# Two expert layers from float32 matmuls to three float32r passes

### What is the reference?

```python
mod = (silu(c) @ wmod).reshape(2, 6, 1, -1)          # sa, ca, ga, sb, cb, gb
h = layernorm(x) * (1 + ca) + sa
x = x + ga * attention(h)                            # l2-normed q and k, softmax, @ Wout, layernorm
h = layernorm(x) * (1 + cb) + sb
logits = h @ router_w.T                              # 8 experts, top 2, softmax over the two
gate, up = split(h @ w1[e].T)                        # w1: 8 x 352 x 256
y = sum over the two experts of weight * ((silu(gate) * up) @ w2[e].T)   # w2: 8 x 256 x 176
x = x + gb * y
```

### What was edited?

The products of `up` (hT with w1) and `down` (aT with w2) become three float32r matmuls each: high by high, high by low, low by high. The high part of the weights is what a transfer from memory into a float32r tile leaves; for the low part ScalarE writes the negated high part, and a transfer that adds into its destination brings the weights once more from memory. hT and aT are split by a copy on ScalarE and a subtraction on VectorE. All transfers of expert weights are now issued from GpSimd, among its root jobs. Buffers are laid over one another anew to make room, and the tables that place the jobs from the first step on are changed, with the PSUM banks.

```diff
-POOL_ORDER = ["a0", "a1", "q00", "a2", "k0", "q01", "k1", "k2", "q10", "k3", "q11", "k4", "q20", "q21", "q30", "q31", "c0", "d0", "c1", "d1"]
-ROOTS = [name for name in POOL_ORDER if name[0] != "q"]
+POOL_ORDER = ["a0", "a1", "q00", "a2", "k0", "q01", "k1", "k2", "q10", "k3", "q11", "k4", "q20", "q21", "q30", "q31", "wh0", "wh1", "c0", "wl0",
+              "wh2", "vh", "d0", "wl1", "wh3", "wl2", "wl3", "vl", "c1", "d1"]
+ROOTS = [name for name in POOL_ORDER if name[0] in "akcd"]
...
-PE_MID = {4: ["qp21"], 9: ["wo00", "wo01"], 14: ["wo03", "qp30"], 15: ["qp31"], 17: ["wo10"], 18: ["z11", "wo11"], 20: ["qt30", "wo12"],
-          25: ["z20", "z21"], 26: ["ht0", "wo20", "lg0"], 27: ["wo21"], 30: ["up0"]}
-PE_AT = {0: ["kt4", "qp20"], 7: ["qt20"], 8: ["z00"], 10: ["z01", "qt21"], 13: ["wo02"], 16: ["z10"], 20: ["wo13"], 21: ["qt31"], 28: ["wo22"],
-         30: ["wo23"],
-         32: ["z30", "z31", "wo30", "wo31", "wo32", "wo33", "up1", "up2", "at00", "up3", "down00", "ht1", "at01", "lg1", "up4", "up5", "at02", "down01", "down02", "at10", "up6", "up7", "at11", "down10", "at12", "down11", "down12"]}
+PE_MID = {2: ["qp21"], 9: ["wo00", "wo01"], 10: ["qt21", "wo02"], 13: ["qp30"], 17: ["wo10", "qp31", "z11"], 18: ["wo11"], 19: ["wo12", "wo13"],
+          21: ["qt30", "qt31"], 25: ["wo20", "z21"], 26: ["lg0"], 28: ["wo22"], 29: ["wo23"]}
+PE_AT = {0: ["kt4", "qp20"], 6: ["qt20"], 8: ["z00", "z01"], 12: ["wo03"], 16: ["z10"], 24: ["z20"], 25: ["ht0"], 26: ["wo21"], 30: ["up0"],
+         32: ["z30", "z31", "wo30", "wo31", "wo32", "wo33", "up1", "up2", "at00", "up3", "down00", "ht1", "lg1", "at01", "up4", "up5", "at02", "down01", "up6", "at10", "down02", "up7", "at11", "down10", "at12", "down11", "down12"]}
 
 ACT_START = ["gw", "xt0", "xt1", "xg0", "za2", "qp00", "xt2", "kv0", "qp01", "kv1", "xg1", "za3", "vh0", "kv2", "za4", "xt3", "qp10", "vh1", "xt4",
              "kv3", "qt00", "qt01", "kt0", "qp11", "kv4", "qt10", "vh2", "vh3", "mod1", "mod2", "kt1", "kt2", "qt11", "kt3", "vh4"]
-ACT_MID = {1: ["kt4"], 12: ["qt21"], 15: ["qp30"], 17: ["oc1"], 22: ["qt31"], 26: ["ht0"]}
-ACT_AT = {3: ["qp20"], 5: ["qp21"], 8: ["qt20", "oc0"], 16: ["qp31"], 20: ["qt30"], 25: ["oc2"], 26: ["ex0"]}
-ACT_END = ["oc3", "silu0", "silu1", "silu2", "at00", "ht1", "silu3", "ex1", "at01", "silu4", "silu5", "at02", "at10", "silu6", "silu7", "at11",
-           "at12"]
+ACT_MID = {7: ["qp21"], 8: ["qt20"], 14: ["qp30"], 17: ["oc1"], 18: ["qp31"], 22: ["wn1"], 25: ["oc2"], 27: ["ex0"]}
+ACT_AT = {0: ["kt4"], 2: ["qp20"], 8: ["oc0"], 10: ["qt21"], 21: ["wn0", "qt30", "qt31"], 25: ["ht0", "hh0"], 29: ["vn", "wn2"]}
+ACT_END = ["oc3", "wn3", "silu0", "silu1", "silu2", "at00", "silu3", "ht1", "hh1", "ex1", "at01", "silu4", "silu5", "at02", "silu6", "at10", "silu7",
+           "at11", "at12"]
...
-DVE_END = ["wo23", "z30", "z31", "wo30", "wo31", "wo32", "gated0", "wo33", ">c1", "gated1", "<c1", "x1", ">d1", "gated2", "<d1", "m1", "gated3",
-           "lg1", "rw1", "gated4", "gated5", "out0", "gated6", "gated7", "out1"]
+DVE_MID = {2: ["rows"], 4: ["qs20"], 10: ["qt21"], 20: [">c0"], 21: ["x0", "qt30"], 26: ["wo21"]}
+DVE_AT = {7: ["qt20", "qs21", "z00", "z01"], 8: ["wo00", "wo01"], 11: ["wo02", "wo03"], 16: ["qs30", "z10", "wo10"], 17: ["z11"],
+          18: ["qs31", "wo11"], 19: ["wo12", "wo13"], 20: ["<c0"], 21: ["qt31"], 23: [">d0"], 24: ["z20", "<d0", "m0", "wo20", "z21"], 25: ["lg0"],
+          26: ["rw0"], 27: ["wo22"], 29: ["hl0"]}
+DVE_END = ["wo23", "z30", "z31", "wo30", "wo31", "wo32", "wo33", "gated0", ">c1", "gated1", "<c1", "x1", ">d1", "at00", "<d1", "m1", "gated2", "hl1",
+           "lg1", "gated3", "rw1", "at01", "gated4", "at02", "gated5", "gated6", "at10", "gated7", "at11", "at12", "out0", "out1"]
...
+        (wq_sb, xT), (act, aT, aT_lo, o_sb) = over(
+            (("wq_sb", [P, 4, KC, BANK], F32), ("xT", [P, KC, N], F32)),
+            (("act", [P, TILES, ROWS], F32), ("aT", [P, RT, P], F32R), ("aT_lo", [P, RT, P], F32R), ("o_sb", [P, TILES, D], F32)))
+        sb("keep_queries", [P, 4 * KC * BANK + KC * N])
+        (x_rest, z, kn, wmod_sb, _, wkv_sb, wkv_centred, silu_rows, mean_of), (w1_hi, w1_lo) = over(
+            (("x_rest", [P, KT - TILES, D], F32), ("z", [P, KT, D], F32), ("kn", [P, KT, DH], F32), ("wmod_sb", [P, 3, KC, BANK], F32),
+             ("keep_early", [P, KC * N], F32), ("wkv_sb", [P, KC, 2 * DH], F32), ("wkv_centred", [P, KC, 2 * DH], F32),
+             ("silu_rows", [P, KC, P], F32), ("mean_of", [P, P], F32)),
+            (("w1_hi", [P, 4, KC, 2, 2 * INNER], F32R), ("w1_lo", [P, 4, KC, 2, 2 * INNER], F32R)))
+        sb("keep_w1", [P, 2 * 4 * PIECE])
+        (q_squares, qn, xg), (w2_hi, w2_lo) = over(
+            (("q_squares", [P, 2, 4, DH], F32), ("qn", [P, GH, DH], F32), ("xg", [P, KC, TILES * P], F32)),
+            (("w2_hi", [P, RT, D], F32R), ("w2_lo", [P, RT, D], F32R)))
+        sb("keep_w2", [P, 2 * RT * D])
+        silu = sb("silu", [P, 2, 2, INNER])
...
-            for job in ("xt4", "kt4", "mod1", "mod2"):
-                sp.wait_ge(ready(job), nth(job))
-            for i in range(4):
-                sp.dma_start(w1_sb[:, i, :, :, :].rearrange("p k e f -> p (k e f)"), w1[i, :, :]).then_inc(dma_w1[i], 16)
-            sp.dma_start(w2_sb[:, :, :].rearrange("p r f -> p (r f)"), w2).then_inc(dma_w2, 16)
...
+            def load_w1_high(i):
+                if i == 0:
+
+                    for job in ("xt4", "kt4", "kv4", "vr4", "mod1", "mod2"):
+                        pool.wait_ge(ready(job), nth(job))
+                pool.dma_start(w1_piece(HI, i), w1[i, :, :]).then_inc(dma_w1_hi[i], 16)
+
+            def load_w1_low(i):
+                pool.wait_ge(w1_negated, i + 1)
+                pool.dma_start(w1_piece(LO, i), w1[i, :, :], accum_op=ALU.add).then_inc(dma_w1_lo[i], 16)
+
+            def load_w2_high():
+                pool.wait_ge(ready("qt31"), nth("qt31"))
+                pool.dma_start(w2_hi[:, :, :].rearrange("p r f -> p (r f)"), w2).then_inc(dma_w2_hi, 16)
+
+            def load_w2_low():
+                pool.wait_ge(w2_negated, 1)
+                for a, b in ((0, 6), (6, RT)):
+                    pool.dma_start(w2_lo[:, a:b, :].rearrange("p r f -> p (r f)"), w2[:, a * D:b * D], accum_op=ALU.add).then_inc(dma_w2_lo, 16)
+
             for name in POOL_ORDER:
-                if name[0] == "q":
+                if name == "vh":
+                    load_w2_high()
+                elif name == "vl":
+                    load_w2_low()
+                elif name[:2] == "wh":
+                    load_w1_high(int(name[2]))
+                elif name[:2] == "wl":
+                    load_w1_low(int(name[2]))
...
+            def negate_w1(i):
+
+                act_e.wait_ge(dma_w1_hi[i], 16)
+                nc.scalar.activation(w1_lo[:, i, :, :, :].rearrange("p k e f -> p (k e f)"),
+                                     w1_hi[:, i, :, :, :].rearrange("p k e f -> p (k e f)").bitcast(F32), ACT.Copy, scale=-1.0).then_inc(w1_negated, 1)
...
-                    whole(job, aT[:, r, :].rearrange("p r q -> p (r q)"))
+                    high_part(job, aT[:, r, :].rearrange("p r q -> p (r q)"))
...
+                elif job == "vn":
+                    act_e.wait_ge(dma_w2_hi, 16)
+                    nc.scalar.activation(w2_lo[:, :, :].rearrange("p r f -> p (r f)"), w2_hi[:, :, :].rearrange("p r f -> p (r f)").bitcast(F32),
+                                         ACT.Copy, scale=-1.0).then_inc(w2_negated, 1)
+                elif job[:2] == "wn":
+                    negate_w1(int(job[2]))
+                elif job[:2] == "hh":
+                    t = int(job[2])
+                    act_e.wait_ge(free(f"ht{t}"), nth(f"ht{t}"))
+                    nc.scalar.copy(hT_hi[:, t, :, :].rearrange("p k q -> p (k q)"), hT[:, t, :, :].rearrange("p k q -> p (k q)")).then_inc(h_high, 1)
...
+                elif kind == "hl":
+                    t = int(n)
+                    dve.wait_ge(h_high, t + 1)
+                    nc.vector.tensor_tensor(hT_lo[:, t, :, :], hT[:, t, :, :], hT_hi[:, t, :, :], ALU.subtract).then_inc(h_low, 1)
+                elif kind == "at":
+                    r = slice(4 * int(n[1]), min(4 * int(n[1]) + 4, RT))
+                    low_part(job, aT_lo[:, r, :].rearrange("p r q -> p (r q)"), aT[:, r, :].rearrange("p r q -> p (r q)"))
...
-                pe.wait_ge(dma_w1[i], 16)
-                pe.wait_ge(free(f"ht{t}"), nth(f"ht{t}"))
+                pe.wait_ge(dma_w1_lo[i], 16)
+                pe.wait_ge(h_low, t + 1)
                 for e in range(2):
                     for k in range(KC):
-                        mm = pe.matmul(pS[n % 2][:, e, 0:2 * INNER], hT[:, t, k, :], w1_sb[:, i, k, e, :], start=(k == 0), stop=(k == KC - 1))
+                        for q, (h_part, w_part) in enumerate(((hT_hi, w1_hi), (hT_hi, w1_lo), (hT_lo, w1_hi))):
```

(43 more changed lines are left out.)

### Where does the old version spend its time?

One profiled execution on the slowest core, in us unless ns is written; L12 is line 12 of the kernel. 1 busy time (PEld: TensorE's weight loads), 2 busy tenths in 40 slices (PEclk: granted clock), 3 DMA queues, 4 the chain that ended last, 5 costly groups with the idle time before them and its releaser, 6 DMA issues.

```text
span 191.9 us, 2501 instructions; the slowest of 8 cores (189.5 to 191.9 us)
## 1 busy us (share of the span) xinstructions
PE 183.2 (95%) x806; PEld 137.9 (72%) x806; DVE 146.4 (76%) x313; ACT 107.7 (56%) x220; POOL 34.5 (18%) x66
## 2 busy tenths in 40 slices
PE   6989699999999999999999999999999989999993
PEld 3565558577868788886688888688877856777682
DVE  2457657968988989998658998999999988852311
ACT  3156867697967576574866556672856050273230
POOL 0113836600367000000760002030000001100000
PEclk9999999999999999999999999999999999999999
DMA  3997781006990000000000000000000000000000
GB/s 90 266 323 214 268 314 51 0 0 212 282 388 24 0 0 3 2 0 0 0 2 3 0 0 0 0 0 3 0 0 2 0 0 0 3 0 0 27 0 27
DMA packets 4124, 12.03 MB, mean 63 GB/s; under 512 B 400, under 2 KB 1936, under 8 KB 3984
## 3 DMA queue, kind: packets, MB, share of 16 engines
q1 hardware_dynamic: 4112, 11.88, 19.1%
HBM read 11.61 MB, written 0.26 MB: 62 GB/s over the span
## 4 chain that ended last, share of the span: by engine, by line
PE 53%; DVE 11%; issue 2%; POOL 1%; DVEq 0%; POOLq 0%
PE pO L1039 15%; PE pS L1017 12%; PE pS L982 10%; PE pO L993 5%; PE pY L948 3%; DVE plo L824 3%; DVE psums L834 3%; PE pX L948 3%; DVE acc L691 2%; PE pX L968 1%; PE pY L940 1%; PE pX L926 1%; PE pY L926 1%; POOL root_y L352 1%; DVE z_sums L677 1%
## 5 line engine op out<-in xcount | busy, mean ns | idle before, releaser
L1017 PE MATMUL pS<-qT,kT 128*128 128x512 f32 x192 | 50.6, 399 | 0.0
L524 ACT ACTIVATE phi<-pS 128x1024 fp32r<-128x1024 f32 x32 | 33.0, 1032 | 25.3 <-PE pS L1017 25.3
L1017 PEld LDWEIGHTS pS<-qT,kT 128*128 128x128 f32 x192 | 35.5, 188 | 8.0 <-issue 0.5
L824 DVE TENSOR_TENSOR plo<-p,phi 128x1024 fp32r<-128x1024 f32 x32 | 39.0, 1220 | 1.9 <-ACT p L530 1.5
L1039 PE MATMUL pO<-phi,v 128*128 128x512 f32 x128 | 37.3, 413 | 0.0
L530 ACT ACTIVATE p<-pS 128x1024 f32<-128x1024 f32 x32 | 33.0, 1031 | 0.0
L834 DVE TENSOR_TENSOR psums<-psums,p 128x1024 f32<-128x1024 f32 x24 | 29.3, 1220 | 0.2
L1039 PEld LDWEIGHTS pO<-phi,v 128*128 128x128 f32 x128 | 23.9, 188 | 6.2 <-issue 1.0
L352 POOL TENSOR_TENSOR root_y<-root_v,pool_c 128x2 f32<-128x2 f32 (+2 forms) x12 | 10.8, 900 | 75.9 <-DVE root_v L578 74.2
L1039 PE MATMUL pO<-plo,v 128*128 128x512 f32 x64 | 20.2, 396 | 0.6 <-DVE plo L824 0.6
L982 PE MATMUL pS<-w_sb,hT 128*128 128x352 f32 x64 | 19.8, 460 | 0.0
(11 more groups left out here) (176 smaller groups left out, 242.3 us busy)
## 6 DMA issues: line engine op xcount, KB each, us to landing
w_sb<-in_w SPq DMA_DIRECT2D x4, 704.0 KB, 9.2
wq_sb<-in_wq SPq DMA_DIRECT2D x4, 512.0 KB, 13.0
wout_sb<-in_wout SPq DMA_DIRECT2D x4, 512.0 KB, 18.5
wmod_sb<-in_wmod SPq DMA_DIRECT2D x3, 512.0 KB, 12.2
w_sb<-in_w SPq DMA_DIRECT2D x1, 1408.0 KB, 13.6
x_rest<-in_x SPq DMA_DIRECT2D x3, 256.0 KB, 10.0
x_own<-in_x SPq DMA_DIRECT2D x1, 256.0 KB, 3.8
wkv_sb<-in_wkv SPq DMA_DIRECT2D x1, 256.0 KB, 6.7
```

What stands on the lines that cost most here:

```text
L524: nc.scalar.activation(phi[:, t % 3, :].rearrange("p (c n) -> p c n", c=CH), src, ACT.Exp, scale=16.0).then_inc(phi_ready, 1)
L824: nc.vector.tensor_tensor(plo[:, t % 2, :], p32[:, t % 3, :], phi[:, t % 3, :], ALU.subtract).then_inc(plo_ready, 1)
L1017: mm = pe.matmul(pS[t % 2][:, c, :], kT[:, a, j * P:(j + 1) * P], qT[:, g % 2, m, c * BANK:(c + 1) * BANK], start=(s == 0), stop=(s == 2))
```

### How long did it take before?

| what | value |
|---|---|
| median of 3 runs | 193.75 us (193.68 to 195.69) |
| the profiled execution | 193.73 us, span 191.9 us on its slowest core |
| spans of the eight cores | 189.5 to 191.9 us |
| PE busy | 183.2 us (95%) |
| DVE busy | 146.4 us (76%) |
| ACT busy | 107.7 us (56%) |
| POOL busy | 34.5 us (18%) |
| chain that ended last | PE 53%, DVE 11%, issue 2%, POOL 1% |

### What happened to the run time?

Change in run time: +2.2%.

The changed kernel takes 197.97 us (median of 4 runs, 197.71 to 198.42) against 193.72 us for the kernel before. The ratio is 1.022, with a 95% interval of 1.019 to 1.025: it is slower by 2.2%.

The account below looks back on a forecast made before the run. The prediction took TensorE to set the pace behind the attention loop and summed 193.75 - 5.1 + 0.3 + 0.4 + 1.2 = 190.55 us. It predicted 190.5 us, range 186.8 to 195.5.

Parts of the forecast that it names:

- The gain of the three passes: Behind the attention loop, seven up projections gain 3.5 us and two tiles of down 1.6 us, together 5.1 us.
- The negations on ScalarE: Five negations of weights on ScalarE, 4.2 us of them behind step 29 of the attention loop, cost 0.3 us.
- The splits of hT and aT: Short added ScalarE and VectorE steps between transposes and products, mostly hidden, cost 0.4 us.
- The late transfers: 2.1 MB added from about 156 us arrive just in time for down00 near 165.7 us; slower accumulation costs 1.2 us.
- The strongest way to the other side: Adding transfers at half rate: TensorE stands about 7 us before down00, 195.6 us; slower by over 1% had 0.22.

### Why was the prediction wrong?

**The main cause.** The slowdown is two things in a row: on the slowest core TensorE waited 4.3 us for the low part of w2 before the first `down` job (`down00`), and then ran at half clock for some 9 us, which cost 4.2 us more (from that job to the last matmul it was 23.2 us, against 19.0 us in a kernel whose wait was filled with unused matmuls and whose clock stayed up). The low part was late because its transfers add, at 208 to 218 GB/s, and were issued at 155.9 us behind the fourth piece of w1, 12 us after they could have gone. With the same work, but w2's adding transfers issued ahead of those of w1's fourth piece, the kernel took 0.981 of the time before; with the negations moved ahead as well it took 189.55 us, against 197.97 us for the change and 193.85 us for the kernel before beside it.

**The gain of the three passes: right, and somewhat oversized.** The forecast took 3.5 us for the seven `up` jobs behind the attention loop and 1.6 us for the two tiles of `down`, 5.1 us in all. In the kernel with the negations and transfers moved ahead the `up` jobs measured 13.7 us against 16.7 us of the chain that ended last (4.09 + 1.91 + 3.89 + 1.91 + 1.91 us on its slowest core, against 4.73 + 2.37 + 4.83 + 4.74 us), and the `down` jobs 8.1 us against 9.5 us, so they gained 3.0 and 1.4 us. The new products cost about what the forecast took: 1.96 us an `up` against 1.95, and 4.06 us a tile of `down` against 4.2. It was the old ones that it had too dear, at 2.45 and 5.0 us from the lengths of their records, which overlap those of their neighbours; in the chain they took 2.38 and 4.76 us.

**The negations on ScalarE: right that they hide.** The forecast added 0.3 us for 4.2 us of ScalarE behind step 29 of the attention loop. No cost of them is seen: from the first scores to the first `up` behind the loop it was 120.5 us before (38.9 to 159.4 us, core 3) and 120.0 us after (38.6 to 158.6 us, core 0). That is a gain of 0.5 us, about what the eighth `up`, inside the loop, saves (2.37 us before, 1.92 us after), which the forecast had left out. The tables of the loop changed with it, so the negations' own cost was not measured apart.

**The splits of hT and aT: nearly right.** Expected were 0.4 us. With the negations and transfers moved ahead, the chain from the first `up` behind the loop to the last matmul takes 25.8 us against 29.5 us before, 3.7 us less, where its products gained 4.4 us. So 0.6 us went. Some 0.4 us of it is no split but an order: TensorE stands 0.54 us for the copy of hT of the second row tile, of which a transpose placed in between (`at01`) used to leave 0.12 us.

**The late transfers: here the forecast failed.** Its term was 1.2 us, and the waits measured 4.9 us, 0.6 us before the third `up` behind the loop (`up3`) and 4.3 us before `down00`. It saw that the fourth negation of w1 sits behind the last oT copy, that 2.1 MB must then be added, and that `down00` needs them near 165.7 us (165.9 us measured). But it took the rate of the plain loads, about 310 GB/s, as the likely one, and added 1.2 us for the doubt. An adding transfer moves 208 to 218 GB/s here with the DMA engines full; with the add taken away, and all else in its place, the same transfers ran at 353 to 401 GB/s on core 0 and the kernel took 190.94 us. At 210 GB/s 2.1 MB need 10 us and not 6.8, and with 3 us of issue and latency they are in at 169 to 170 us, which is what the trace shows. The Trainium skill, DMA: Bandwidth & Descriptors, section Measured, has 341 GB/s for a transfer of 1 MB that GpSimd issues from HBM, for one core with its neighbour idle; the plain ones here, on eight busy cores, lie around it (262 to 401 GB/s), and the adding ones far below. The strongest way to the other side, as it was put, was an add at half rate with a wait of 7 us and 195.6 us. The mechanism of the slow add was right, and the rate of 208 to 218 GB/s is a little above half of the plain one. But its price was summed wrong: 193.75 - 5.1 + 0.3 + 0.4 + 7 is 196.4 us, which lies, like 195.6 us, outside the range given, and any slowdown of over 1% had a chance of 0.22 only.

**What no step of the forecast had: the clock.** Even that worst case charged the wait alone. The wait was 4.3 us, less than the 7 us feared, and yet the time came out 1.6 us above the 196.4 us of that case, since the granted clock fell from 1.00 to 0.50 in it and stayed there until about 179.5 us: twelve `down` matmuls took 2.90 us in place of 1.43, and two `up` jobs 5.54 us in place of 3.89. With six unused matmuls put before `down00`, and the data as late as before, the clock stayed at 1.00 and the kernel took 195.02 us, 2.95 us less, although the filler was longer than the wait on some cores. The Trainium skill, TensorE: Matmul & The Clock Gate, section Loop structure matters more than you think, warns of loops with a long wait for a transfer between matmuls, after which these run cold. The trace agrees, with a single such wait of 4.3 us.

**The sum, with the sizes as measured.** 193.7 - 0.5 (loop) - 4.4 (products) + 0.6 (splits and order) gives 189.4 us, where the kernel with all moved ahead took 189.55 us. With 0.6 and 4.3 (waits before `up3` and `down00`) and 4.2 (half clock) it gives 198.5 us, against 197.97 us; core 0, from which the waits are taken, is the slowest of that profile.

### What carries over to other kernels?

Price a wait of TensorE twice: its own length, and the slow work behind it if the clock falls, which here was as dear as the wait. When transfers are issued from an engine that keeps to a list, ask of each entry what it stands behind: w2's transfers were ready to go 12 us before they went, and moving one entry turned a kernel 2.2% slower into one 1.9% faster. And take the rate of a transfer that adds from a transfer that adds, or fetch its weights so early that it doesn't matter.

### What did the runs show of the hardware?

- Transfers that add to float32r tiles in SBUF ran at 208 to 218 GB/s on core 0 with the DMA engines' share at 1.0 and more; the same transfers without the add ran at 353 to 401 GB/s there, and at 262 to 399 GB/s on core 1. GpSimd took 0.86 us for each such instruction with the add and 0.53 us without.
- The granted clock fell within an idle stretch of 4.3 us and came back late: on core 0 TensorE was busy from 170.2 us, and the clock was at 1.00 from about 179.5 us. On core 1, which idled 6.2 us, the clock fell earlier (its mean was 0.62 from 165 to 170 us, where core 0 had 1.00 until 168 us) and was back before 175 us (0.70 from 170 to 175 us and 1.00 after), so the longer wait did not have the longer stretch of slow work. What sets its length was not tried.
- Float32r matmuls with a new set of weights each cost nearly the same per column for 512, 352 and 256 columns: 6 in 1.38 us, 12 in 1.91 us and 12 in 1.43 us, so 0.45, 0.45 and 0.47 ns. Three of them took about a fifth less than one float32 matmul (0.48 against 0.59 us for 352 columns).
- Two neighbouring cores that issued such transfers within a microsecond or two of each other did not start alike: without the add, bytes began to flow some 1.3 us after the first core's issue and some 2.7 us after the second's, in all four pairs of one profile. The reason was not tried.
